# A graph convolution's edge sort: read-backs two units ahead, and the attribute store on ScalarE's queue

## What was changed

In the list, a slot unit's `post` and `hots` now stand two passes behind its `back` (one before), its `pick` and `hots_store` three (two before), its `store` four (three before). The store of the turned attributes leaves SyncE's `store` item and is issued by ScalarE in the unit's `pick` item, one pass behind the copy that makes its source.

```diff
-            while post_at < len(posts) + 3 and (
+            while post_at < len(posts) + 4 and (
                     min(post_at, len(posts) - 1) // slot_units * SORTED + SORTED + 3
                     + min(post_at, len(posts) - 1) % slot_units * SORTED // slot_units <= n or n >= len(sort_units) + 3):
-                for what, q in (("back", post_at), ("post", post_at - 1), ("hots", post_at - 1), ("pick", post_at - 2),
-                                ("hots_store", post_at - 2), ("store", post_at - 3)):
+                for what, q in (("back", post_at), ("post", post_at - 2), ("hots", post_at - 2), ("pick", post_at - 3),
+                                ("hots_store", post_at - 3), ("store", post_at - 4)):
...
+        def cols_of(n):
+            return slice(0, tiles_in(slot_list[n][1]) * TILE)
...
                 if what == "store":
                     w, i = slot_list[n]
-                    sp.wait_ge(turned_copied, n + 1)
-                    sp.dma_start(slot_attr[n, :, 0:tiles_in(i) * TILE], turned[n % TURNED_BUFS][META:REC, 0:tiles_in(i) * TILE]).then_inc(attr_out[n % TURNED_BUFS], 16)
                     if i < SORTED:
...
+                if what == "pick":
+                    act.wait_ge(turned_copied, n + 1)
+                    act.dma_start(slot_attr[n, :, cols_of(n)], turned[n % TURNED_BUFS][META:REC, cols_of(n)]
+                                  ).then_inc(attr_out[n % TURNED_BUFS], 16)
```

## What the kernel has to compute

```python
C = 0.5 * (jnp.cos(edge_length * PI / CUTOFF) + 1.0)
C = C * (edge_length <= CUTOFF) * (edge_length >= 0.0)
h = z
for l in range(L):
    W = ssp(edge_attr @ mlp_w1[l] + mlp_b1[l]) @ mlp_w2[l] + mlp_b2[l]
    W = W * C[:, None]
    xf = h @ conv_w1[l]
    msg = xf[src] * W
    agg = jax.ops.segment_sum(msg, dst, num_segments=N)
    x2 = agg @ conv_w2[l] + conv_b2[l]
    h = h + (ssp(x2) @ lin_w[l] + lin_b[l])
return h
...
x = _layernorm(x + _L0_gnn_ref(x, edge_index, edge_weight, edge_attr_100, ...), axis=-1)
```

## The kernel as it stood

| | |
|---|---|
| time, median of 3 runs | 7131.77 us (7128.3 to 7140.92) |
| time of the profiled execution | 7144.56 us |
| its span | 7142.4 us |
| busy over the span: PE, DVE, ACT, POOL | 89%, 72%, 61%, 70% |
| DMA | 1498.42 MB, mean 210 GB/s |
| granted TensorE clock, mean | 0.928 |

### Its profile

The page is one execution under the profiler, slowest core; times in us unless marked ns, Lnnn a source line. Parts: engine busy times, 40 slices in busy tenths (PEclk is TensorE's granted clock), DMA queues, the critical chain, the costliest instruction groups (busy, mean ns, idle before and its releaser), DMA issues. The chain is left out here.

```text
span 7142.4 us, 212533 instructions
## 1 busy us (share of the span) xinstructions
PE 6353.3 (89%) x74697; PEld 4957.2 (69%) x74697; DVE 5148.2 (72%) x9244; ACT 4356.0 (61%) x7015; POOL 4993.5 (70%) x5220
## 2 busy tenths in 40 slices
PE   2444459999999999999999999999999999999997
PEld 1222237777777777777777777777777777777775
DVE  7777647777767777777777677777677777677776
ACT  1222236666666666666666666666666666666665
POOL 5666647777757777577777577777577776777773
PEclk8555569999999999999999999999999999999998
DMA  6777777777767777677777677777677776677775
GB/s 174 231 228 237 235 217 211 215 212 214 212 184 213 214 212 215 194 202 214 214 213 213 186 211 214 213 215 213 182 214 212 214 215 199 196 213 214 215 212 179
DMA packets 999936, 1498.42 MB, mean 210 GB/s; under 512 B 174440, under 2 KB 565540, under 8 KB 998564
## 3 DMA queue, kind: packets, MB, share of 16 engines
q1 hardware_dynamic: 781606, 1103.52, 50.1%
q0 software_dynamic: 166528, 334.50, 18.8%
q10 hardware_dynamic: 50750, 46.60, 2.1%
HBM read 1298.80 MB, written 187.83 MB: 208 GB/s over the span
## 5 line engine op out<-in xcount | busy, mean ns | idle before, releaser
L804 POOL DMA_INDIRECT xg<-xf_rows,src_all x4392 | 4154.1, 946 | 1646.0 <-issue 1337.8
L1497 PEld LDWEIGHTS p_w<-w_sb,ssp 128*128 128x128 f32 x16008 | 2114.3, 192 | 958.7 <-issue 932.9
L1488 PE MATMUL p_lin<-attr_sb,w_sb 101*128 101x512 f32 (+1 forms) x4048 | 2148.8, 612 | 65.8 <-DVE ssp L1233 32.3
L883 ACT ACTIVATE x_act<-p_lin 128x512 f32<-128x512 f32 (+1 forms) x2024 | 1199.2, 592 | 1637.5 <-PE p_lin L1488 1611.9
L1497 PE MATMUL p_w<-w_sb,ssp 128*128 128x128 f32 x16008 | 2122.9, 275 | 0.0
L887 ACT ACTIVATE x_act<-x_act,half_col 128x512 f32<-128x512 f32 (+1 forms) x2024 | 1452.2, 718 | 65.7
L1233 DVE SCALAR_TENSOR_TENSOR ssp<-p_lin,x_act 128x512 f32<-128x512 f32 (+1 forms) x2023 | 1374.4, 679 | 26.0 <-issue 9.9
L885 ACT ACTIVATE x_act<-x_act 128x512 f32<-128x512 f32 (+1 forms) x2024 | 1267.2, 626 | 64.6
L1533 PE MATMUL p_win<-slot_hot,msg 128*128 128x168 f32 x7224 | 1185.9, 307 | 4.0 <-DMA slot_hot<-slot_hots 3.9
L1533 PEld LDWEIGHTS p_win<-slot_hot,msg 128*128 128x128 f32 x7224 | 1049.3, 191 | 4.4 <-DMA slot_hot<-slot_hots 4.1
L1224 DVE TENSOR_TENSOR p_w<-p_w,b_all 128x512 f32<-128x512 f32 (+1 forms) x1182 | 814.1, 689 | 297.1 <-PE p_w L1497 227.8
(11 more groups left out here) (156 smaller groups left out, 2649.2 us busy)
## 6 DMA issues: line engine op xcount, KB each, us to landing
slot_hot<-slot_hots SPq DMA_DIRECT2D x844, 336.0 KB
attr_sb<-attr_t SPq DMA_DIRECT2D x1101, 200.0 KB
attr_sb<-slot_attr SPq DMA_DIRECT2D x843, 200.0 KB
pick<-slot_pick SPq DMA_DIRECT2D x844, 125.0 KB
onehot<-near_hot SPq DMA_DIRECT2D x1102, 64.0 KB
xg<-xf_rows,src_all POOLq DMA_INDIRECT x4392
slot_hots<-hots_new SPq DMA_DIRECT2D x140, 336.0 KB, 8.4
back<-slot_rows SPq DMA_DIRECT2D x140, 208.0 KB, 8.9
```

What stands on the lines that cost most here:

```text
L804: nc.gpsimd.indirect_dma_start(out=xg[g % XG_BUFS][:, t * P:(t + 1) * P], out_offset=None, in_=xf_rows[p], in_offset=bass.IndirectOffsetOn ...
L883: nc.scalar.activation(x, p_lin[s][:, 0:width(u)], ACT.Abs).then_inc(abs_done, 1)
L1488: nc.tensor.matmul(p_lin[s][:, 0:width(u)], w1[w], attr_sb[j][0:lin_rows, 0:width(u)], start=True, stop=True).then_inc(lin_done, 1)
L1497: mm = nc.tensor.matmul(p_w[s][:, cols], ssp[s][:, cols], w2[p], start=True, stop=True)
```

## On the chip

New time over old: 0.9968, so close to no change.

| | before | changed |
|---|---|---|
| median of 20 runs | 7143.18 us | 7119.46 us |
| lowest to highest | 7128.3 to 7152.71 us | 7111.05 to 7135.63 us |
| ratio, 95% interval | | 0.9968 (0.9962 to 0.9974) |
| span of the profiled execution | 7142.4 us | 7114.4 us |
| first matmul of the edge loop | 1006.6 us | 973.0 us |

The kernel became 0.32% faster, about 24 us, where 77 us were forecast; the measured time lies 7 us above the stated range. The forecast subtracted its 77 us from 7132 us, the median of the first three runs; over 20 runs the kernel before took 7143 us, so 11 us of the distance between 7055 and 7119 us come from that base and the rest from a gain under a third of the forecast one. In the traces the edge loop begins 33.6 us sooner and the whole span is 28.0 us shorter, so the sort made the gain and the loop gave nothing more.

The account below looks back on a forecast made before the run. The prediction took the sort to be held by SyncE's too full queue and late read-backs, above a DMA floor of 4.5 us. Gaining 0.5 us in each of 154 units, 77 us off 7132 us, gave 7055 us, range 6995 to 7112 us.

Parts of the forecast that it names:

- Which stage bounds, and that the edge loop is untouched: Only the sort, the first 1,000 us or so, changes; the edge loop behind it, PE busy 57.8 of 60 us, does not.
- SyncE's queue is too full, and the store should leave it: Sort: SyncE's queue carried 99.37 MB; moving the store takes out about 20 MB and 0.6 to 0.7 us of issue per unit.
- The read-back comes too late, and asking one unit sooner covers its landing: Sort: read-backs land 9.2 us after issue; asking 5.8 us sooner covers that, for about 5 us more at the end.
- The DMA engines need 4.5 us of a 5.83 us unit, so 1.3 us are free, of which 0.5 can be had: Sort: 4.5 us of DMA is the unit's floor; 0.5 us gained above it in 154 units makes 77 us.
- The risk named, ScalarE held at its issue: Sort: ScalarE, held at its store's issue, delays copies; 0.2 us per unit gives 7163 us; slower by over 0.2%: chance 0.06.

Follow-up runs that it names:

- the second attribute store: The changed kernel with ScalarE issuing the attribute store twice, the second time to a scratch tensor nobody reads; 7315.51 us, 1.0244 of the kernel before.

## Afterwards

### Why the prediction was wrong

**Which stage bounds, and that the edge loop is untouched: right.** The forecast said that only the sort changes. The edge loop begins 33.6 us sooner and the span is 28.0 us shorter.

**SyncE's queue is too full, and the store should leave it: right in direction only.** The reading rested on a landing time of 9.2 us, longer than a unit, and on one read-back whose issue held SyncE for 8.23 us. That was the longest such issue of all 154, where the median is 1.44 us, and it came 8 us after a transfer of 2,560 KB that stands once in the stretch; TensorE's 10.11 us of idle time beside it had begun before that issue. With the store alone on ScalarE the kernel took 0.9967 (0.9957 to 0.9978) of the time before, which is the whole gain. But the queue was not the limit. With the attribute store left out of ScalarE's queue altogether, SyncE's own transfers landed in about half the time (read-backs 6.1 in place of 11.7 us), and the kernel took 7009 us. The two queues feed the same engines. The Trainium skill's page DMA: Bandwidth & Descriptors, section Issuing engines are not separate DMA queues, says this outright, and that issuing from several engines saves only time at the issue. On the first the runs agree, by the landing times just given; no run shows whether the 0.3% gained is that saved time.

**The read-back comes too late, and asking one unit sooner covers its landing: this gave nothing that the runs can tell from noise.** With the read-ahead alone the kernel took 0.9994 (0.9985 to 1.0004). VectorE's wait for read-backs fell, from 101.9 to 32.7 us of a 540 us stretch, and 62.0 us of waits for the table and pick stores appeared. In the changed kernel, with a fourth buffer for tables and picks, the waits for stores went and the one for read-backs rose from 30.0 to 71.5 us, while the kernel took 7114 us, the same within noise. When every transfer is late, an earlier request for one makes the next one the last. With the store on ScalarE as well the read-ahead was worth 2 us by the medians (7121 to 7119 us), also within noise; the read-back meanwhile took 11.7 us to land in place of 9.2.

**The DMA engines need 4.5 us of a 5.83 us unit, so 1.3 us are free, of which 0.5 can be had: this is the step that failed.** It took the mean busy share of 16 engines, 78%, for how full they are. Between 300 and 900 us the unit went from 5.83 to 5.50 us, but over the whole sort only 33.6 us were gained, 0.22 us for each of 154 units in place of 0.5, and 24 us by the medians. The sort was already running against its fullest DMA engines at that mean. The number that shows it: with the pick store made 128 rows high in place of 125, which adds bytes and takes away no issue, the changed kernel fell from 7119 to 7011 us, the rate rose from 246 to 275 GB/s and the mean share from 0.81 to 0.86. Without the change the same three rows took 117 us off (7143 to 7026 us). With the changed kernel's attribute store cut into 96 and 4 rows, one issue more for the same bytes, the time fell to 7058 us.

So the main cause of the measured outcome is this: the sort is held by unevenly loaded DMA engines, and the change moved the same transfers in the same shape to another queue and another time. That gave 24 us, all of it with the store's move; 108 us lay in the shape of one store.

How a shape loads the engines is stated by the Trainium skill's page DMA: Bandwidth & Descriptors, in the section Why a DMA increments its semaphore by 16 and not by 1: a transfer issued by SyncE or ScalarE runs on the largest number of engines, 16 at most, that divides the slowest dimension of both its sides, and takes the lowest-numbered ones. By that rule 125 rows use 5 engines, 100 rows 10, and 96 or 128 rows 16. An estimate from that rule of the Trainium skill and the sizes in the DMA view: in a unit each of the five lowest engines gets 25 KB of picks, 20 of attributes, 20 of record load, 21 of tables and 13 of read-back, 99 KB, each of the six highest 34 KB; with 128 rows the five have 82 KB. If 99 KB take the measured 5.50 us, one KB more on the fullest engines in each of 154 units costs 8.6 us. By that estimate the second attribute store (20 KB) costs 171 us, the 8 KB one (2 KB) 17 us, and the cut into 96 and 4 rows (6 KB less) gives back 51 us; measured were 196, 30 and 61 us. The 128 rows (17 KB less) would give 145 us and gave 108, where GpSimd's scatters became the limit. The scatters' own bytes and some smaller transfers are left out of it, and it does not give the mean share: 67 KB on average against 99 would be about two thirds, and the view, which counts the time of packets and not their bytes, has 0.81.

The traces do not name a packet's engine, so the split was not seen directly. But their DMA packets can be counted as they overlap in time, and the counts fit it. From 300 to 840 us, of the pick store's packets (those of 1,024 bytes) at most 9 were in flight at once in any run with 125 rows, and up to 20 and 16 in the two runs with 128. Of the packets of 2,048 bytes, the attribute store's and the record load's, at most 14 were in flight in any run whose stores are 100 rows high, and up to 18 with the store cut into 96 and 4 rows. Packets of one engine can overlap, so these are not counts of engines: in the changed kernel up to 7 pick packets were in flight, though more than five in only 0.1% of their time, against 8% with 128 rows. Of all its packets together fewer than five were in flight in 0.3% of the 540 us, yet ten or fewer in 26%, which reads as a few engines at work throughout while others stood idle. With 128 rows, ten or fewer were in flight in 17%.

**The risk named, ScalarE held at its issue: real, and small.** The median issue of the record load rose from 0.29 to 1.17 us once the store stood ahead of it (300 to 840 us), and GpSimd's wait for ScalarE's copies still fell, from 96.6 to 63.6 us. A second, small store of 8 KB in the same place cost 30 us, so there was little room for more.

What stays open: of those 30 us, how much is the issue and how much the 8 KB; and why the store's move gave its 24 us, be it SyncE's time saved or a better mixing of the two queues. With the pick store at 128 rows its units also begin at other addresses in DRAM; no run separates that from the row count, though cutting the attribute store in two left all addresses as they were.

### What to carry to other kernels

A mean DMA share of 0.8 can be a full DMA system. Before moving transfers between queues or asking for them earlier, look at the row count of each large one, and try a multiple of 16 where padding costs little (128 for 125, and 96 and 4 for 100, are the two tried here); then see whether landing times fall. If an earlier request removes one wait and an equal one appears at another transfer, and landing times rise, the wait is not for that transfer but for the engines they share.

### What the runs showed of the hardware that was not expected

- 125 against 128 rows in one store of 125 KB a unit changed how soon the others landed: the read-back from 11.7 to 7.0 us, the table store from 9.7 to 6.8 us.
- The issue of the record load on ScalarE's queue, with a 200 KB store issued ahead of it, took a median of 1.17 us in place of 0.29 us.
- With the 128-row store GpSimd's scatters of 128 rows took 1.06 us each on average (median 0.96 us), with 0.3 us between two; four for a unit of records make 5.4 us, 518 us for the 386 scatters of the stretch. That is the next floor of this sort, and its busy time of 409 of 540 us does not show it.
